# Fused adaLN block (linear attention and a top-2 LoRA feed-forward): router intermediates in PSUM, states masked on ScalarE, values laid out by head, new engine orders and a new start

**Profiler page.** The page is one execution under the profiler, slowest core; times in us unless marked ns, Lnnn a source line. Parts: engine busy times, 40 slices in busy tenths (PEclk is TensorE's granted clock), DMA queues, the critical chain, the costliest instruction groups (busy, mean ns, idle before and its releaser), DMA issues.

```text
span 285.9 us, 11372 instructions
## 1 busy us (share of the span) xinstructions
PE 256.4 (90%) x4392; PEld 227.8 (80%) x4392; DVE 228.7 (80%) x659; ACT 169.6 (59%) x402; POOL 186.1 (65%) x251
## 2 busy tenths in 40 slices
PE   1599999999999999898989989898999989798562
PEld 1469888889889889888888878887997989798452
DVE  2739987888877999788897879687788989979870
ACT  2647657558686877584756657574652776656310
POOL 2539753748768778587594949486673867776451
PEclk9999999999999999999999999999999999989987
DMA  7970322131231212120201212130221240221312
GB/s 214 361 268 13 93 73 70 40 85 40 57 95 28 89 40 76 39 78 22 67 31 39 76 40 76 39 77 21 77 64 32 57 96 3 76 55 57 106 59 75
DMA packets 26244, 21.45 MB, mean 75 GB/s; under 512 B 3648, under 2 KB 25280, under 8 KB 26192
## 3 DMA queue, kind: packets, MB, share of 16 engines
q1 hardware_dynamic: 24752, 20.51, 25.1%
q10 hardware_dynamic: 1440, 0.22, 0.5%
HBM read 12.31 MB, written 4.23 MB: 58 GB/s over the span
## 4 chain that ended last, share of the span: by engine, by line
PE 74%; issue 10%; DVE 7%; POOL 4%; ACT 2%; ACTq 2%; DMA 1%; POOLq 1%; DVEq 0%
PE ps L327 47%; PE ps L330 16%; PE ps L425 5%; PE ps L383 3%; PE ps L537 2%; DVE pT L1357 2%; ACTq L716 2%; POOL X L1109 1%; POOL h2Tlo L1080 1%; PE ps L503 1%; DVE z L1440 1%; DVE wsel L1422 1%; ACT xn L744 1%; DVE up L1390 1%; POOL rstd L1028 1%
## 5 line engine op out<-in xcount | busy, mean ns | idle before, releaser
L327 PE MATMUL ps<-wqkv_hi,hThi 128*128 128x512 f32 (+1 forms) x128 | 46.4, 362 | 0.0
L327 PE MATMUL ps<-wqkv_lo,hThi 128*128 128x512 f32 (+1 forms) x128 | 43.7, 341 | 0.0
L327 PE MATMUL ps<-wqkv_hi,hTlo 128*128 128x512 f32 (+1 forms) x128 | 43.4, 339 | 0.0
L1357 DVE TENSOR_TENSOR pT<-ps,dmask 128x1024 f32<-128x1024 f32 x32 | 37.7, 1217 | 3.3 <-PE ps L327 3.1
L1046 POOL TENSOR_TENSOR qk<-rotc,rots 128x256 f32<-128x256 f32 x32 | 24.5, 765 | 20.8 <-DVE rots L1307 20.8
L1095 POOL TENSOR_TENSOR rrms<-ms,half 128x2 f32<-128x2 f32 x16 | 11.6, 726 | 34.0 <-DVE ms L1377 34.0
L1028 POOL TENSOR_TENSOR rstd<-ve,half 128x2 f32<-128x2 f32 x32 | 22.3, 698 | 9.5 <-ACT neg L727 9.5
L1109 POOL TENSOR_TENSOR X<-X,up 128x512 f32<-128x512 f32 x16 | 20.6, 1290 | 9.5 <-DVE up L1463 9.4
L327 PEld LDWEIGHTS ps<-wqkv_hi,hTlo 128*128 128x128 f32 x128 | 24.3, 190 | 3.0
L327 PEld LDWEIGHTS ps<-wqkv_hi,hThi 128*128 128x128 f32 x128 | 24.4, 190 | 2.9 <-issue 0.4
L756 ACT ACTIVATE hT<-ps,modT 128x256 f32<-128x256 f32 x32 | 16.3, 561 | 16.4 <-PE ps L383 16.4
(11 more groups left out here) (111 smaller groups left out, 812.5 us busy)
## 6 DMA issues: line engine op xcount, KB each, us to landing
X<-in_x SPq DMA_DIRECT2D x16, 256.0 KB, 4.3
vx<-v SPq DMA_DIRECT2D x64, 64.0 KB, 2.5
out<-X SPq DMA_DIRECT2D x16, 256.0 KB, 2.2
gate_a<-gates_dram SPq DMA_DIRECT2D x16, 128.0 KB, 3.5
gate_b<-gates_dram SPq DMA_DIRECT2D x16, 128.0 KB, 3.6
wmod<-in_wmod SPq DMA_DIRECT2D x1, 1024.0 KB, 11.0
wqkv<-in_wqkv SPq DMA_DIRECT2D x1, 768.0 KB, 7.2
wmod<-in_wmod SPq DMA_DIRECT2D x1, 512.0 KB, 4.2
```

The lines of the kernel that those rows point to most:

```text
L327: return pe.matmul(out, lhsT, rhs, start=start, stop=stop)
L1357: dve.tensor_tensor(pT[t][:].rearrange("p f r n x q -> p (f r) (n x q)"), scores_ps[:, :, t * NH * 2 * C:(t + 1) * NH * 2 * C], dmask[:], ...
```

**Timings so far.**

| what | value |
|---|---|
| time, median of 3 runs | 286.87 us (286.51 to 287.26) |
| the profiled execution: its time, its span | 287.81 us, 285.9 us |
| TensorE matmul busy | 256.4 us (90%) |
| VectorE (DVE) busy | 228.7 us (80%) |
| GpSimd (POOL) busy | 186.1 us (65%) |
| ScalarE (ACT) busy | 169.6 us (59%) |
| chain that ended last, by engine | PE 74%, issue 10%, DVE 7%, POOL 4% |
| mean of one 128x512 matmul, wqkv_lo with hThi | 341 ns, x128 |

**Reference program.**

```python
mod = (silu(c) @ wmod).reshape(16, 6, 1, 256); sa, ca, ga, sb, cb, gb = mod     # 16 batches, E = 256
ga, gb = (sign(g) * max(|g|, 0.25) for g in (ga, gb))
h = layernorm(x) * (1 + ca) + sa                     # x: 16 batches x 256 tokens x 256
q, k, v = h @ Wq, h @ Wk, h @ Wv                     # 16 heads of 16; rotary on half of q's and k's dims
# linear attention with a decay per head: out = (q * q_decay) @ kv_state + (q k^T * dmask) @ v,
#   kv_state <- r^C * kv_state + (k * k_decay)^T @ v   (any chunk length C gives the same result; the kernel has C = 64)
x = x + ga * (rms_norm(attn) * rms_w) @ Wo
h = layernorm(x) * (1 + cb) + sb
w_dense = two largest of softmax(h @ router_w^T) over 8 experts, divided by their sum, 0 elsewhere
x = x + gb * (h @ weight^T + 2 * sum_e w_dense[e] * (h @ A_e^T) @ B_e^T)        # 8 LoRA experts of rank 16
```

**Patch.** Router: the logits, LoRA projections, logit differences, ranks and the two selected exponentials stay in the F1 bank of PSUM; f1_evac and the GpSimd subtraction go, and VectorE does a small copy and the subtraction instead. States: VectorE's three maskings become a copy, the decays run on unmasked sums, and ScalarE masks afterwards with four scaled copies. Values: ScalarE makes a second copy of V, sorted by head, as a contiguous operand of the state matmuls. Banks and all engine orders are new: q and k are now projected for batch i+2, and the feed-forward lags by up to nine batches. Start: nine constant tables come in one load instead of nine, the projection weights load before x of batch 1, their split is done in two column parts, silu goes first on VectorE, and TensorE does 16 transposes of the identity before the modulations and 12 after the first t1, with results that nobody reads.

```diff
+SMALL = {"rcos": NT * 8, "rsin": NT * 8, "qdecay": NH * C, "kdecay": H, "cdecay": NH, "even_odd": 2, "rms_w": NH, "mine": 4,
+         "least": NE * NE}
+
+BANKS = {0: [("WO", -2), ("KV0", 1), ("QK1", 2)],
+         1: [("TQ0", 1), ("F2", -8)],
+         2: [("T4", -7), ("TQ1", 1), ("T1", 3)],
+         3: [("SC0", 0), ("SS", -1), ("QK0", 2)],
+         4: [("SC1", 0), ("T5", -8), ("KV1", 1)],
+         5: [("SC2", 0), ("F1", -7)],
+         6: [("SC3", 0), ("O0", 0)],
+         7: [("V", 1), ("O1", 0)]}
+MOD_BANK, GATE_BANK = 6, 4
 BANK = {use: k for k, uses in BANKS.items() for use, _ in uses}
 
 FREED = {"T1": ("hT_done", 1), "QK0": ("plain_done0", 1), "QK1": ("plain_done1", 1),
-         "V": ("v_done", 1), "TQ0": ("qdT_done", 1), "TQ1": ("qdT_done", 1), "KV0": ("kvm_done", 2), "KV1": ("kvm_done", 2),
+         "V": ("vk_done", 1), "TQ0": ("qdT_done", 1), "TQ1": ("qdT_done", 1), "KV0": ("state2_done", 2), "KV1": ("state2_done", 2),
          "SC0": ("pT_done", 2), "SC1": ("pT_done", 2), "SC2": ("pT_done", 2), "SC3": ("pT_done", 2),
          "O0": ("aT_done", 1), "O1": ("aT_done", 1), "SS": ("ms_done", 1), "WO": ("up_done", 1),
-         "T4": ("h2T_done", 1), "F1": ("lg_done", 1), "T5": ("zlo_done", 1),
+         "T4": ("h2T_done", 1), "F1": ("z_done", 1), "T5": ("zlo_done", 1),
          "F2": ("up2_done", 1)}
...
-        kvm = sb("kvm", [P, 3, NH, C])
+        raw = two("raw", [P, 3, NH, C])
         state = two("state", [P, 3, NH, C])
...
+        f1_ps = bank("F1")[:, 0:NT * (NA + NE)].rearrange("p (t c) -> p t c", t=NT)
+        lg_ps = f1_ps[:, :, NA:NA + NE]
+        routing = bank("F1")[:, NT * (NA + NE):]
+        ldiff_ps = routing[:, 0:NT * NE * NE].rearrange("p (t i j) -> p t i j", t=NT, i=NE)
+        rank_ps, sel_ps = (routing[:, NT * NE * (NE + k):NT * NE * (NE + k + 1)].rearrange("p (t e) -> p t e", t=NT)
+                           for k in range(2))
...
+            sp.dma_start(wqkv[:], a["wqkv"].rearrange("(k p) n -> p k n", p=P)).then_inc(S["wqkv_loaded"], 16)
             load(1)
-            sp.dma_start(wqkv[:], a["wqkv"].rearrange("(k p) n -> p k n", p=P)).then_inc(S["wqkv_loaded"], 16)
             load(2)
             load(3)
...
+            def transpose_identity(n):
+
+                for _ in range(n):
+                    pe.transpose(ps[:, GATE_BANK, 0:P], ident[:], ident[:])
+
+            pe.wait_ge(S["ident_loaded"], 16)
+            transpose_identity(16)
...
+                if b == 0:
+                    transpose_identity(12)
...
-                                rhs = v[b % 2][C * f:C * f + C, t].rearrange("p (m d n r x) -> p n r x m d", m=2, n=NH, r=2, x=2)
-                                last = mm(kv_ps[f][C * x:C * x + C, at:at + C], lhsT, rhs[:, n, x])
+                                first = (2 * n + x) * C
+                                last = mm(kv_ps[f][C * x:C * x + C, at:at + C], lhsT,
+                                          vk[b % 2][C * f:C * f + C, t, first:first + C])
...
-                pe.wait_ge(S["state2_done"], b + 1)
+                pe.wait_ge(S["state_done"], b + 1)
...
             for i in range(2, 13):
-                project(i + 1, 0)
-                t5(i - 7)
-                t4(i - 5)
+                scores(i)
+                values(i + 1)
+                t4(i - 7)
                 out_proj(i - 2)
-                project(i + 1, 1)
-                scores(i)
-                base(i - 7)
-                t1(i + 3)
-                f1(i - 5)
-                lora_b(i - 7)
-                values(i + 1)
+                lora_b(i - 9)
+                t5(i - 8)
+                f1(i - 7)
                 t2(i + 1)
                 inter(i)
                 kv(i + 1)
                 sum_squares(i - 1)
                 pv(i, 0)
                 pv(i, 1)
-
-            project(14, 0)
+                project(i + 2, 0)
+                base(i - 8)
+                project(i + 2, 1)
+                t1(i + 3)
...
-            loads = (("rcos", rcos), ("rsin", rsin), ("qdecay", qdecay), ("kdecay", kdecay), ("cdecay", cdecay),
-                     ("even_odd", even_odd), ("rms_w", rmsw), ("own", own), ("least", least))
-            for name, dst in loads:
-                act.dma_start(dst[:], a[name]).then_inc(S["consts_loaded"], 16)
+            act.dma_start(small[:], a["small"]).then_inc(S["consts_loaded"], 16)
...
+            def values_by_head(b):
+
+                if not on(b):
+                    return
+                act.wait_ge(S["v_ps"], b + 1)
+                act.wait_ge(S["v_done"], b + 1)
+                if b >= 2:
+                    act.wait_ge(S["kv_ps"], b - 1)
+                for t, rows in enumerate((P, C)):
+                    last = act.activation(vk[b % 2][0:rows, t].rearrange("p (s m d) -> p m d s", m=2, d=D),
+                                          bank("V")[0:rows, t * E:(t + 1) * E].rearrange("p (m d s) -> p m d s", m=2, d=D), ACT.Copy)
+                last.then_inc(S["vk_done"], 1)
...
+            def same_head(b):
+
+                if not on(b):
+                    return
+                act.wait_ge(S["state2_done"], NH * (b + 1))
+                if b >= 2:
+                    act.wait_ge(S["inter_ps"], b - 1)
+                elif b == 0:
+                    act.wait_ge(S["consts_loaded"], 16)
+                for j in range(4):
+                    last = act.activation(state[b % 2][:, :, :, D * j:D * j + D], raw[b % 2][:, :, :, D * j:D * j + D], ACT.Copy,
+                                          scale=mine[:, j:j + 1])
+                last.then_inc(S["state_done"], 1)
...
-                    dve.wait_ge(S["inter_ps"], b - 1)
-                s = state[b % 2]
+                    dve.wait_ge(S["state_done"], b - 1)
+                s = raw[b % 2]
                 even = kv_ps[0][:, 0:2 * NH * C].rearrange("p (c n e) -> p c n e", c=2, n=NH)
                 odd = kv_ps[1][:, 0:NH * C].rearrange("p (n e) -> p n e", n=NH)
-                same = own[:].unsqueeze(1).broadcast_to([P, NH, C])
-                dve.tensor_tensor(s[:, 0], even[:, 0], same, ALU.mult)
-                dve.tensor_tensor(kvm[:, 1], odd, same, ALU.mult).then_inc(S["kvm_done"], 1)
-                dve.tensor_tensor(kvm[:, 2], even[:, 1], same, ALU.mult).then_inc(S["kvm_done"], 1)
-                dve.wait_ge(S["kvm_done"], 2 * b + 1)
                 for n in range(NH):
-                    last = dve.scalar_tensor_tensor(out=s[:, 1, n], in0=s[:, 0, n], scalar=cdecay[:, n:n + 1],
-                                                    in1=kvm[:, 1, n], op0=ALU.mult, op1=ALU.add)
-                last.then_inc(S["state1_done"], 1)
-                dve.wait_ge(S["kvm_done"], 2 * b + 2)
-                dve.wait_ge(S["state1_done"], b + 1)
+                    dve.tensor_copy(s[:, 0, n], even[:, 0, n]).then_inc(S["state0_done"], 1)
                 for n in range(NH):
-                    last = dve.scalar_tensor_tensor(out=s[:, 2, n], in0=s[:, 1, n], scalar=cdecay[:, n:n + 1],
-                                                    in1=kvm[:, 2, n], op0=ALU.mult, op1=ALU.add)
-                last.then_inc(S["state2_done"], 1)
+                    dve.wait_ge(S["state0_done"], NH * b + n + 1)
+                    dve.scalar_tensor_tensor(out=s[:, 1, n], in0=s[:, 0, n], scalar=cdecay[:, n:n + 1], in1=odd[:, n],
+                                             op0=ALU.mult, op1=ALU.add).then_inc(S["state1_done"], 1)
+                for n in range(NH):
+                    dve.wait_ge(S["state1_done"], NH * b + n + 1)
+                    dve.scalar_tensor_tensor(out=s[:, 2, n], in0=s[:, 1, n], scalar=cdecay[:, n:n + 1], in1=even[:, 1, n],
+                                             op0=ALU.mult, op1=ALU.add).then_inc(S["state2_done"], 1)
...
+            def largest_logit(b):
+                if not on(b):
+                    return
+                dve.wait_ge(S["f1_ps"], b + 1)
+                if b >= 2:
+                    dve.wait_ge(S["lsub_done"], b - 1)
+                    dve.wait_ge(S["ldiff_done"], b - 1)
+                dve.tensor_copy(lg[b % 2][:], lg_ps).then_inc(S["lg_done"], 1)
+                dve.reduce_max(lmax[b % 2][:], lg_ps, AX_X).then_inc(S["lmax_done"], 1)
+
             def logits_less_max(b):
                 if not on(b):
                     return
                 p = b % 2
+                dve.wait_ge(S["lmax_done"], b + 1)
+                if b >= 2:
+                    dve.wait_ge(S["lexp_done"], b - 1)
+                dve.tensor_tensor(lsub[p][:], lg_ps, lmax[p][:].unsqueeze(2).broadcast_to([P, NT, NE]),
+                                  ALU.subtract).then_inc(S["lsub_done"], 1)
+
+            def logit_differences(b):
+                if not on(b):
+                    return
                 dve.wait_ge(S["lg_done"], b + 1)
-                dve.reduce_max(lmax[p][:], lg[p], AX_X).then_inc(S["lmax_done"], 1)
-                dve.wait_ge(S["lmax_done"], b + 1)
-                if b >= 2:
```

(256 more changed lines are left out.)

614 lines of the change are left out of this document (286 added, 328 removed).

**Outcome.** Faster: a run takes 7.3% less time than it did.

The kernel takes 267.07 us (median of 4 runs, 265.4 to 267.9) against 287.06 before (median of 4, 286.51 to 290.81): a ratio of 0.927, 95% interval 0.918 to 0.936.

The account below looks back on a forecast made before the run. The prediction took TensorE to set the loop's pace: 286.9 us, minus 6 for the loop's hole, minus 2.5 at the start, drain even, gives 278.4 us, range 271.5 to 285.

Parts of the forecast that it names:

- Direction, and that TensorE sets the pace: Whole kernel: the time falls, chance 0.84, because TensorE sets the loop's pace, busy 38.42 of 40 us.
- The missing term: State matmuls reading V by head: no saving forecast; two value copies a batch appear only as ScalarE's added work.
- Masks on ScalarE: Loop: four masking copies a batch on ScalarE, which inter and the state matmuls wait for, entered as added work.
- The strongest counter-argument: ScalarE's copies open a new 1 us hole a turn, longer drain adds 2 us: 290 us; chance of slower 0.11.
- The conflict over SBUF: VectorE's selection, 1748 ns, conflicts with GpSimd; PSUM frees over 1 us a batch, mostly slack in the loop.
- The hole in the loop: Before the transposes of q and k: 9 us of waiting in play, a third returned, so minus 6 us.
- The 0.8 us: TensorE's wait per loop turn before the transposes of q and k, from 5.0 us in 120 us.
- The drain: End of kernel: one or two batches more of feed-forward, counted even with the shorter router chain.
- The start: Before the first projection: one load gives about 1.5 us, earlier transposes about 1 us; minus 2.5 us together.
- the slow clock: First projections: 0.63 us a matmul read as TensorE's slow clock; earlier transposes should give about 1 us.
- the sum: Whole kernel: 286.9 - 6 (loop) - 2.5 (start), near 278.4 us, with the drain even.

**Why the prediction was wrong.**

The main cause of the 20 us is that the changes of operations and of the start are worth about 16 us in the new orders, and the forecast had counted the two largest of them as nothing and as a cost. With the new orders and banks and the other parts put back, the kernel took 284.1 us, 0.985 of the time of before (4 us less); with everything, 0.927. Put back one at a time in the changed kernel, the masking on VectorE costs 5.6 us, the strided V 5.0, the old start 2.8, the selection in SBUF 1.1 by the medians: 14.5 together. The intervals of the first two ratios lie clear of the changed kernel's, those of the last two overlap it.

That the parts also depend on the new orders is shown for two. The sorted V brought nothing in the old kernel (1.003), where its copy on ScalarE came on top and the state matmuls waited 3.8 us for it; the 5.0 us above were measured with the copy made either way. And the decays of the states, two inputs in SBUF, took 270 to 314 ns each in the kernel before, so there was nothing to win at them there. The old orders with all the other parts were not run.

- **Direction, and that TensorE sets the pace: right.** Its busy share of the span went from 90% to 94%.
- **The missing term.** The forecast had no saving for V by head and counted its copies only as ScalarE's load. The 24 state matmuls of a batch took 1.05 us reading every eighth element of V and 0.57 us reading a packed row, 0.48 x 16 = 7.7 us of TensorE. With the strided operand alone put back the kernel took 272.1 us (0.946 of before against 0.927), 5.0 more than the changed one. The diff showed the operand's layout change, and the trace of before showed 24 matmuls of 64 columns in 1.05 us beside the 24 of the same size against the states in 0.4 (151.00 to 151.40): the question was there to be asked. The Trainium skill, on its page "SBUF — State Buffer", section "Door 1: The DMA port swizzle", says that accesses that cross to another 16-byte line pay a penalty. At every eighth f32, 32 bytes apart, each one does, and the trace agrees (1.05 against 0.57 us).
- **Masks on ScalarE, entered only as a cost.** The strongest counter-argument was a new hole of 1 us a turn behind ScalarE's copies. ScalarE's busy time did rise from 169.6 to 194.9 us, but TensorE waited only about 1 us for its V copies in all, and no wait in the profile is put down to the masked states. What the step overlooked is that unmasked sums let the decays read PSUM. With the masking alone back on VectorE the kernel took 272.6 us, 5.6 more: a pair of decays stood 2.50 us beside GpSimd instead of 0.46, and two waits before the last scores cost 3.9 us; the rest is not traced. As the decays of the kernel before never stood, this is a loss that the new orders would have brought and the masks on ScalarE avoid.
- **The conflict over SBUF: right in kind, and nearly right to be called off the path for the selection.** It fell from 1159 ns in the mean over the kernel to 183, and with ranks and selection alone back in SBUF the kernel took 268.2 us, which the noise does not separate from 267.1. The same conflict mattered at the decays, which stand before the last scores. "SBUF — State Buffer", section "Who interferes with whom", in the Trainium skill states that a VectorE instruction with two SBUF inputs contends with a GpSimd instruction that reads SBUF; the selection and the two long decays agree (1159 against 183 ns, 2.50 against 0.46 us).
- **The hole in the loop, forecast at minus 6 us: the right place, the size too large.** The 0.8 us were multiplied by 11 turns, but the trace of before held six such waits, 5.0 us in all; 1.3 are left, 3.7 less. New waits took most of that back: TensorE's idle time between 16 and 220 us fell from 6.0 to 4.7. With the new orders alone a full turn took 14.95 us against 15.9. In the changed kernel an undisturbed one takes 14.5 (130.31 to 144.78): 1 us from the orders, 0.5 from the packed V; the next one takes 16.0.
- **The drain, forecast at nothing: the second large miss.** TensorE's idle time after 220 us fell from 13.6 to 5.7 us, and the waits for the router's z from 5.7 to 0.4. The step took the one or two batches more of feed-forward left for the drain as a burden. They are other batches' products that TensorE runs while a router chain finishes (a reading of the orders, not tried alone). With the new orders alone the idle time after 220 us was 9.8 us, 3.8 less than before. In the changed kernel it rises by 2.9 us (to 8.6) with the masking back on VectorE and by 1.1 (to 6.8) with the selection back in SBUF; the three add up to 7.8 of the 7.9 us. The waits for z came down with the orders already, to 1.6 us.
- **The start, minus 2.5 us: the size right, with half a reason.** The first projection came 2.8 us earlier, and with the old start alone put back the time rose by 2.8, with intervals that overlap. The loads that held ScalarE are shown (moments at 8.23 us instead of 5.64). In the changed kernel's profile the 16 matmuls of the first modulations took 1.93 us instead of 3.58, but the projections still took 0.63 us each until 16 us. The prediction called these 0.63 us the slow clock; in the kernel before, the granted clock is shown as 1.00 there, so only the length of the matmuls speaks for a slow clock. What the transposes are worth by themselves was not run.

The failed step is thus the sum. The saving of the state matmuls by V in head order was put at nothing without a reason (7.7 us of TensorE, 5.0 of the time), the masks on ScalarE stood only as a cost (5.6 us when put back), and the drain was set even without a row (7.9 us less idle time); the one loop term that it had was too large (6 against 3.7 us of that hole).

**What to carry to other kernels.**

When a change copies data into another layout, price the reader: find its matmuls in the trace and compare them with others of the same size. When VectorE and GpSimd both work all the time, look for VectorE instructions with both inputs in SBUF whose length varies, and above all for those just before something that TensorE needs; here one input in PSUM freed them. A new order can bring such a conflict where there was none, so look again after reordering. A better order and cheaper operations are not independent: test a part in the kernel that it will live in, and say what the test leaves in place. The strided V cost 5 us in the one kernel with the copy made anyway; copy and packed reading together brought nothing in the other.

**What the runs showed of the hardware.**

- The selection of before starts in the middle of one GpSimd instruction and ends only after the next. Timeline of VectorE, then GpSimd, of the kernel before:

```profile
162.36 1.81 DVE L1422 SCALAR_TENSOR_TENSOR wsel<-rank,lexp 128x16 f32<-128x16 f32 x1
```

```profile
161.61 1.27 POOL L1102 TENSOR_TENSOR X<-X,up 128x512 f32<-128x512 f32 x1
...
162.84 1.29 POOL L1071 TENSOR_TENSOR hTlo<-hT,hThi 128x512 fp32r<-128x512 f32 x1
```

  It ran from 162.36 to 164.17, GpSimd without a break to 164.13: VectorE did not get in between these two GpSimd instructions. That is no rule, though: of the two decays of 2.50 us, the first ended at 221.16, just after the first GpSimd instruction (221.08), while the next GpSimd instruction had begun at 221.04. The selection's length ranged from 144 to 2140 ns for the same 16 columns.
- Busy transposes did not keep the clock. In the changed kernel TensorE worked from 2.65 us with gaps of at most 0.3 us until 11.3, yet the granted clock was 0.50 from 9.5 to 16 us, the lower level of 1.2 GHz (0.57 over 8 to 16 us, first fence), and 1.00 again from 16. In the kernel before, with idle stretches there, it was shown as 1.00 (second fence), and the first projections were just as slow, 0.63 us until 17.4. The place of the slow stretch changes between executions with the same start: with the selection back in SBUF the first projections took 0.40 us until 12.9 and 0.63 from 13.2; with the masking back on VectorE they took 0.63 until 18.1, and the modulations were slow as well (3.43 us).

```profile
8.00:16.00 8.00, 6.50 (x25) 5.33 (x25) 4.66 (x14) 2.33 (x6) 2.45 (x3) 0.57 1.06 387
```

```profile
8.00:16.00 8.00, 4.27 (x18) 3.72 (x19) 4.79 (x13) 4.76 (x14) 5.01 (x7) 1.00 1.05 364
```
